# A state-space layer and its ternary feed-forward: the step row through TensorE, the weight sums on VectorE, and another order of the first blocks

### What does this kernel compute?

```python
proj = x @ in_proj_w.T                        # 8512 columns: gate 4096, hs 4096, B 128, C 128, dt 64
gate, hbc, dt = jnp.split(proj, [4096, 8448], axis=-1)
hs, B, C = jnp.split(silu(causal_conv4(hbc) + conv_b), [4096, 4224], axis=-1)
dt = softplus(dt + dt_bias)
# along the tokens, per head (64 heads of 64):
state = state * exp(dt_t * A) + (dt_t * x_t) * B_t
y_t = state . C_t
y = rms_norm((y + D * hs) * silu(gate)) * norm_weight
x = layernorm(x + y @ out_proj_w.T)

def ternary_matmul(x, w): return jnp.matmul(x, jnp.sign(w).T)
xq = activation_quant(rms_norm(x))            # s = 127 / max|x| per token; clip(round(s * x)) / s
p = silu(ternary_matmul(xq, W_g)) * ternary_matmul(xq, W_u)
x = layernorm(x + ternary_matmul(p, W_d))
```

### What does the change do?

Four parts. The step row is made on the chip: VectorE scales the identity by the column of steps (`deq_dg`), TensorE multiplies it by a square of ones, ScalarE copies the result to `deq_row`; the DRAM stores and loads of it are gone. The GpSimd sum of two raw weight tiles (128x2048 bf16) is done by VectorE. B, dt and the hs blocks 0 and 1 of x_prev are computed by quarters of x_prev as these land, with the loads in another order; hs blocks get four buffers in this phase and are transposed up to four blocks late. The relu, exp and mix of the first own block move ahead into blocks 30 and 31, and their loads from block 28 to block 24. The diff, cut to its core:

```diff
+    def hs_of(q):
+        return (hs_v + g_v)[q % 4] if q < NOC else hs_v[q % 2]
+
+
+    XT_AT = {q: [q - 4] for q in range(4, 8)}
+    XT_AT.update({8: [4, 5], 9: [6], 10: [7], 11: [8, 9], 12: [10], 13: [11], 14: [12, 13]})
+    XT_AT.update({q: [q - 1] for q in range(15, NOC)})
...
+    def pe_quarter(t, w, banks, c, key):
+
+        for half in range(2):
+            for kc in range(4 * c, 4 * c + 4):
+                mm = t.matmul(pb[banks + half][:, :], w[:, kc * 128:(kc + 1) * 128],
+                              x_prev[:, kc * T + half * 512: kc * T + (half + 1) * 512],
...
+            if c == 3:
+                mm.then_inc(hf.h, hf.up((key, half)))
...
+    def pe_start(t):
+
+        t.wait_ge(wb_ld.h, wb_ld.at(0))
+        for c in range(3):
+            t.wait_ge(x_ld[0][c].h, x_ld[0][c].at(0))
+            pe_quarter(t, w_b, 4, c, "Bp")
+            if c == 0:
+                t.wait_ge(wr_ld[0].h, wr_ld[0].at(0))
+            pe_quarter(t, wring[0], 0, c, 0)
+            if c == 0:
+                t.wait_ge(wdt_ld.h, wdt_ld.at(0))
+            pe_dt_quarter(t, c)
+            if c == 1:
+                t.wait_ge(wr_ld[1].h, wr_ld[1].at(1))
+                pe_quarter(t, wring[1], 2, 0, 1)
+            if c > 0:
+                pe_quarter(t, wring[1], 2, c, 1)
+        t.wait_ge(x_ld[0][3].h, x_ld[0][3].at(0))
+        pe_quarter(t, wring[0], 0, 3, 0)
+        pe_dt_quarter(t, 3)
+        pe_quarter(t, w_b, 4, 3, "Bp")
+        pe_quarter(t, wring[1], 2, 3, 1)
...
     def pe(t):
+        pe_start(t)
+        pe_hs(t, 2, 0)
+        pe_hs(t, 2, 1)
+        pe_hs(t, 3, 0)
+        pe_hs(t, 3, 1)
         t.wait_ge(c_pool.h, c_pool.at("all"))
-        t.wait_ge(wb_ld.h, wb_ld.at(0))
-        pe_bc(t, "Bp")
-        t.wait_ge(wdt_ld.h, wdt_ld.at(0))
+        t.wait_ge(hs_rd.h, hs_rd.at("Bp"))
         t.wait_ge(hev.h, hev.at(("Bp", 1)))
-        pe_dt(t, 0)
-        pe_hs(t, 0, 0)
-        pe_hs(t, 0, 1)
-        t.wait_ge(hs_rd.h, hs_rd.at("Bp"))
-        t.wait_ge(hev.h, hev.at(("Bp", 0)))
...
         t.wait_ge(c_sp.h, c_sp.at("all"))
...
+        pe_hs(t, 4, 0)
         pe_tot(t, 0)
-        for q in range(1, NOC):
+        pe_hs(t, 4, 1)
+        pe_xt(t, 0)
+        for q in range(5, NOC):
             pe_hs(t, q, 0)
+            if len(XT_AT[q]) > 1:
+                pe_xt(t, XT_AT[q][0])
+                pe_s0(t, XT_AT[q][0] - 1)
             pe_hs(t, q, 1)
             pe_head_tables(t, q)
-            pe_xt(t, q - 1)
-            if q >= 2:
-                pe_s0(t, q - 2)
+            pe_xt(t, XT_AT[q][-1])
+            pe_s0(t, XT_AT[q][-1] - 1)
         pe_hs(t, NOC, 0)
         pe_hs(t, NOC, 1)
...
+    def pe_steps(t, h, bank):
+
+        for c in range(4):
+            t.wait_ge(dgq.h, dgq.at(4 * h + c))
+            mm = t.matmul(pb[bank][:, c * 128:(c + 1) * 128], ones_sq[:], deq_dg[:, c * 128:(c + 1) * 128],
+                          start=(c == 0), stop=(c == 3))
+        mm.then_inc(bcf.h, bcf.up(h))
...
         pe_xq(t, 3)
+        t.wait_ge(xqe.h, xqe.at((2, 1)))
+        pe_steps(t, 0, 1)
...
+            if m == 1:
+                t.wait_ge(dqr.h, dqr.at(0))
...
-        if m in (4, 6):
+        if m == 4:
             t.wait_ge(xqe.h, xqe.at((7, 1)))
+        elif m == 6:
+            t.wait_ge(dqr.h, dqr.at(1))
...
-        for m in range(4, 8):
+        pe_gate_up(t, 4)
+        pe_steps(t, 1, 2)
+        for m in range(5, 8):
             pe_gate_up(t, m)
...
+        elif q == 31:
+            dve_mix(v, 0)
...
         v.wait_ge(c_sp.h, c_sp.at("all"))
+        dve_dt_pre(v, 0)
+        dve_hs(v, 0)
+        dve_dt(v, 0)
         dve_bc(v, "Bp")
-        dve_dt_pre(v, 0)
-        dve_dt(v, 0)
-        dve_hs(v, 0)
+        dve_hs(v, 1)
         dve_bt_cum(v, 0)
         dve_w1(v, 0)
+        dve_hs(v, 2)
...
-        for q in range(1, NOC):
+        dve_hs(v, 3)
+        for q in range(4, 15):
+            for k in XT_AT[q]:
+                dve_xw(v, k)
+                if k > 0:
+                    dve_s0(v, k - 1)
+            dve_hs(v, q)
+            dve_head_tables(v, q)
+        for q in range(15, NOC):
             dve_hs(v, q)
             dve_head_tables(v, q)
             dve_xw(v, q - 1)
-            if q >= 2:
-                dve_s0(v, q - 2)
...
         v.tensor_scalar(col(18), col(18), 127.0, None, ALU.mult).then_inc(ln_v.h, ln_v.up((tt, "sfac")))
+        v.wait_ge(ln_v.h, ln_v.at((tt, "deq")))
+        if tt == 4:
+            v.wait_ge(bcf.h, bcf.at(0))
+        v.tensor_scalar(deq_dg[:, tt % 4 * 128:(tt % 4 + 1) * 128], ident[:], col(19), None,
+                        ALU.mult).then_inc(dgq.h, dgq.up(tt))
...
-        v.wait_ge(deq_ld[jg].h, deq_ld[jg].at(0))
+        v.wait_ge(dqr.h, dqr.at(jg))
...
         v.tensor_sub(b[:, 0:1024], r[1][:, 0:1024], r[1][:, 1024:2048])
         v.tensor_sub(b[:, 1024:2048], r[0][:, 1024:2048], r[0][:, 0:1024])
         v.tensor_add(b[:, 2048:3072], r[0][:, 0:1024], r[1][:, 1024:2048]).then_inc(bsd.h, bsd.up(s))
+        v.tensor_add(b[:, 3072:5120], r[0][:], r[1][:]).then_inc(bsx.h, bsx.up(s))
...
+        elif q >= 4:
+            s.wait_ge(trf.h, trf.at(q - 4))
...
+        s.activation(hs_of(q)[:], u_v[q % 2][:], AF.Silu).then_inc(hs_rd.h, hs_rd.up(q))
...
+        elif q == 30:
+            act_relu(s, 0, 0)
+            act_relu(s, 0, 1)
+        elif q == 31:
+            act_exp(s, 0, 0)
+            act_exp(s, 0, 1)
...
-        act_bc(s, "Bp")
-        act_dt(s, 0)
         act_hs(s, 0, 0)
         act_hs(s, 0, 1)
+        act_dt(s, 0)
+        act_bc_evac(s, "Bp")
+        act_hs(s, 1, 0)
+        act_hs(s, 1, 1)
         act_hs_silu(s, 0)
+        act_bc_silu(s, "Bp")
+        act_hs(s, 2, 0)
+        act_hs(s, 2, 1)
+        act_hs_silu(s, 1)
+        act_hs(s, 3, 0)
+        act_hs(s, 3, 1)
         act_w(s, 0)
-        for q in range(1, NOC):
+        act_hs_silu(s, 2)
+        for q in range(4, 13):
+            act_hs(s, q, 0)
+            act_hs(s, q, 1)
+            act_head_tables(s, q)
+            act_hs_silu(s, q - 1)
+        act_hs_silu(s, 12)
+        for q in range(13, NOC):
...
+    def act_steps(s, h, bank):
+        s.wait_ge(bcf.h, bcf.at(h))
+        s.copy(deq_row[:, h * 512:(h + 1) * 512], pb[bank][:, :]).then_inc(dqr.h, dqr.up(h))
...
     def pool(g):
+        g.dma_start(out=w_b, in_=wbc_d[0]).then_inc(wb_ld.h, wb_ld.up(0, 16))
+        pool_x(g, 0, 0)
+        pool_ring(g, 0)
+        g.dma_start(out=w_dt, in_=wdt_d).then_inc(wdt_ld.h, wdt_ld.up(0, 16))
+        pool_x(g, 0, 1)
+        pool_ring(g, 1)
+        pool_x(g, 0, 2)
+        pool_x(g, 0, 3)
+        pool_ring(g, 2)
+        pool_ring(g, 3)
         g.dma_start(out=ident[:], in_=ident_d).then_inc(c_pool.h, c_pool.up("i", 16))
         g.dma_start(out=mask01[:], in_=cumut_d).then_inc(c_pool.h, c_pool.up("all", 16))
-        g.dma_start(out=w_b, in_=wbc_d[0]).then_inc(wb_ld.h, wb_ld.up(0, 16))
-        for c in range(4):
-            pool_x(g, 0, c)
-        g.dma_start(out=w_dt, in_=wdt_d).then_inc(wdt_ld.h, wdt_ld.up(0, 16))
-        for n in range(4):
...
@@ -1510,16 +1629,6 @@
         for j in range(2):
             g.dma_start(out=raw[s % 3][j][:], in_=w[hc + j]).then_inc(rw_ld[s % 3].h, rw_ld[s % 3].up(s, 16))
 
-    def pool_wsum(g, s):
-
-        g.wait_ge(rsg.h, rsg.at(s))
-        if s < 2:
-            g.wait_ge(r1_st[1].h, r1_st[1].at(NTT - 1))
-        else:
-            g.wait_ge(mfd.h, mfd.at((s - 2, 6)))
-        g.tensor_tensor(bsum[s % 2][:, 3072:5120], raw[s % 3][0][:], raw[s % 3][1][:],
-                        ALU.add).then_inc(bsp.h, bsp.up(s))
-
     def pool_ffn(g):
         g.wait_ge(opu.h, opu.at(25))
...
-            if oc == 28:
+            if oc == 24:
...
         for tt in range(NTT):
-            q.wait_ge(ln_v.h, ln_v.at((tt, "deq")))
-            q.dma_start(out=deq_dram[tt // 4, tt % 4], in_=lst[:, tt * 20 + 19: tt * 20 + 20]
-                        ).then_inc(deq_st[tt // 4].h, deq_st[tt // 4].up(tt, 16))
             sp_r1(q, tt)
-            if tt % 4 == 3:
-                h = tt // 4
-                q.wait_ge(deq_st[h].h, deq_st[h].at(tt))
-                q.wait_ge(xqf.h, xqf.at((3, 1)))
-                q.dma_start(out=deq_row[:, h * 512:(h + 1) * 512],
-                            in_=deq_dram[h].rearrange("c p -> (c p)").partition_broadcast(128)
-                            ).then_inc(deq_ld[h].h, deq_ld[h].up(0, 16))
         for k in range(16, 30):
             q.wait_ge(ppr.h, ppr.at(k))
```

More of the change, by code:

```diff
@@ L92, in build_nc @@
     r1_dram = nc.dram_tensor("r1_dram", [NTT, 128, HID], F32, kind="Internal").ap()
-    deq_dram = nc.dram_tensor("deq_dram", [2, 4, 128], F32, kind="Internal").ap()
     p_dram = nc.dram_tensor("p_dram", [14, 128, 2 * T], BF16, kind="Internal").ap()
@@ L173, in build_nc @@
     deq_row = cv(AR5, 24576, T, F32)
+    deq_dg = cv(AR6, 12288, 512, F32)
     gdb = [cv(AR2, 24576 + i * 2048, 512, F32) for i in range(2)]
@@ L293, in build_nc @@
```

(87 more changed lines are left out.)

### What did one profiled run look like?

The page is one execution under the profiler, slowest core; times in us unless marked ns, Lnnn a source line. Parts: engine busy times, 40 slices in busy tenths (PEclk is TensorE's granted clock), DMA queues, the critical chain, the costliest instruction groups (busy, mean ns, idle before and its releaser), DMA issues.

```text
span 2437.4 us, 36936 instructions; the slowest of 8 cores (2419.4 to 2437.4 us)
## 1 busy us (share of the span) xinstructions
PE 2283.7 (94%) x12576; PEld 1084.3 (44%) x12576; DVE 1546.2 (63%) x2204; ACT 1143.8 (47%) x1540; POOL 437.7 (18%) x461
## 2 busy tenths in 40 slices
PE   3999999999999999991599999999999999999998
PEld 1454545555555544440244444444444444444443
DVE  1656668988999843381379999999999950101104
ACT  1445458988898830022334444444444434232220
POOL 1000000000000010000034444444444421000000
PEclk9999999999999999995799999999999999999999
DMA  9734568888888797469965555555556569756557
GB/s 151 117 55 66 80 111 170 167 167 164 169 162 161 167 190 157 78 48 77 83 96 87 87 87 87 87 96 106 110 100 114 99 133 199 152 87 136 115 96 256
DMA packets 99464, 296.91 MB, mean 122 GB/s; under 512 B 12496, under 2 KB 20944, under 8 KB 97232
## 3 DMA queue, kind: packets, MB, share of 16 engines
q0 software_dynamic: 51024, 177.56, 46.0%
q1 hardware_dynamic: 48256, 117.00, 21.8%
HBM read 439.15 MB, written 32.90 MB: 194 GB/s over the span
## 4 chain that ended last, share of the span: by engine, by line
PE 74%; DVE 10%; issue 5%; ACT 5%; DMA 3%; another core or an unknown queue 3%; DVEq 0%; POOL 0%; ACTq 0%; SPq 0%; POOLq 0%
PE pb L683 27%; PE pb L713 18%; PE pb L328 17%; PE pb L579 8%; DVE AR L729 4%; DMA XT<-x_prev 1%; PE pb L448 1%; DVE AR L1078 1%; DVE AR L862 1%; ACT AR L1184 1%; PE pb L371 1%; ACT AR L1183 1%; DVE AR L1079 1%; DMA deq_dram<-lst 1%
## 5 line engine op out<-in xcount | busy, mean ns | idle before, releaser
L683 PE MATMUL pb<-AR 128*128 128x512 bf16 x3360 | 731.7, 380 | 11.0 <-DVE AR L1079 11.0
L683 PEld LDWEIGHTS pb<-AR 128*128 128x128 bf16 x3360 | 326.9, 98 | 415.8 <-issue 27.3
L328 PE MATMUL pb<-AR 128*128 128x512 bf16 x2048 | 459.0, 380 | 0.0
L729 DVE SCALAR_TENSOR_TENSOR AR<-AR,convw_sb 128x1024 f32<-128x1024 bf16 x192 | 246.6, 1284 | 105.0 <-ACT AR L1184 90.9
L1520 POOL TENSOR_TENSOR AR<-AR 128x2048 bf16<-128x2048 bf16 x60 | 244.1, 4069 | 327.0 <-ACT AR L1391 171.9
L328 PEld LDWEIGHTS pb<-AR 128*128 128x128 bf16 x2048 | 195.7, 98 | 220.9 <-issue 2.2
L1380 ACT ACTIVATE AR<-AR 128x2048 bf16<-128x2048 bf16 x64 | 121.9, 1910 | 258.7 <-DMA AR<-wd 258.7
L328 PE MATMUL pb<-XT,AR 128*128 128x512 bf16 x1024 | 228.2, 381 | 0.0
L579 PE MATMUL pb<-AR,XT 128*128 128x512 bf16 x1024 | 224.0, 381 | 0.0
L713 PE MATMUL pb<-AR,XT 128*128 128x512 bf16 x1024 | 221.8, 379 | 0.3 <-ACT AR L1380 0.3
L713 PE MATMUL pb<-AR 128*128 128x512 bf16 x1024 | 221.7, 379 | 0.0
(11 more groups left out here) (180 smaller groups left out, 2408.1 us busy)
## 6 DMA issues: line engine op xcount, KB each, us to landing
AR<-whs POOLq DMA_DIRECT2D x64, 512.0 KB, 7.4
AR<-ab_dram SPq DMA_DIRECT2D x64, 512.0 KB, 6.4
AR<-wd POOLq DMA_DIRECT2D x64, 512.0 KB, 13.0
AR<-wg POOLq DMA_DIRECT2D x63, 512.0 KB, 8.7
AR<-wu POOLq DMA_DIRECT2D x63, 512.0 KB, 8.8
AR<-wgt POOLq DMA_DIRECT2D x32, 512.0 KB, 6.3
AR<-ea_dram SPq DMA_DIRECT2D x64, 256.0 KB, 7.1
AR<-wop POOLq DMA_DIRECT2D x32, 512.0 KB, 7.4
```

The costliest lines, as they stand in the source:

```text
L328: mm = t.matmul(pb[bank][:, :], w[:, kc * 128:(kc + 1) * 128], x[:, kc * T + half * 512: kc * T + (half + 1) * 512], start=(kc == 0), stop ...
L683: mm = t.matmul(bank_of(s, i)[:, :], w[:, kc * 128:(kc + 1) * 128], x[:, kc * 512:(kc + 1) * 512], start=(kc == 0), stop=(kc == 7))
L729: v.scalar_tensor_tensor(u[:], h[:, k:k + T], convw[:, oc * 4 + k: oc * 4 + k + 1], u[:], ALU.mult, ALU.add).then_inc(tap.h, tap.up((key, k)))
```

### How long did it take before?

| | |
|---|---|
| median of 3 runs | 2443.23 us (2441.43 to 2448.87) |
| the profiled execution: its own time | 2439.15 us |
| its span (slowest core, core 7) | 2437.4 us |
| spans of the eight cores | 2419.4 to 2437.4 us |
| busy on core 7 | TensorE 2283.7 us (94%), VectorE 1546.2 (63%), ScalarE 1143.8 (47%), GpSimd 437.7 (18%) |
| TensorE busy, by stretch of core 7 | 0 to 60 us: 23.7 us; 300 to 700: 394.4; 1105 to 1250: 67.0; 1340 to 1700: 355.9 |
| start of the fifth hs block on TensorE (128x512 products) | 93.0 us |
| last product of the output projection, first of the 60 steps | about 1103 us, about 1247 us |

### Faster or slower?

Faster: a run takes 3.4% less time than it did.

The kernel after the change takes 2362.69 us (median), the kernel before 2444.57 us in the same comparison: a ratio of 0.9661, 95% interval 0.9645 to 0.9678, so 3.4% faster. The profiled execution took 2362.9 us; its cores span 2352.1 to 2361.4 us. The forecast range of 2342 to 2380 us holds the time; 2358 us was the likeliest case. In some executions the cores of one die run at a lower clock and the time is longer (one of the kernel after took 2519.02 us); the times and ratios here leave these out.

What follows compares the result with a forecast made beforehand. TensorE was taken to bound the kernel. Minus 70 (hole), 12 (steps), 4 (start) and 2 us (mix) made 88 us less than 2443, about 2356, shaded to 2358 us; range 2342 to 2380 us.

Steps and rivals of the forecast that it cites:

- The idle hole between the output projection and the 60 steps: TensorE waits there for ScalarE and VectorE; without the 4-byte step stores, weights should land in time: minus 70 us.
- the rival clog: Residual stores, not 4-byte ones, clog the DMA engines; with VectorE also not relieved, about 2470 us; chance of slower 0.02.
- 66 us of TensorE's waits: In the hole after the output projection: of 74.5 us of waits for ScalarE and VectorE, about 66 come back.
- 6 us of matmuls at half clock: On the way out of the hole: about 6 us come back from matmuls that ran at half clock.
- 2 us paid for the new spreading products: In the hole: some 2 us go to the products that make the step row and their waits.
- The 60 steps: VectorE, slowed while GpSimd adds, is just slower than TensorE; without GpSimd it becomes the faster engine: minus 12 us.
- The start: 34.8 us of waits for x_prev get filled, but most returns as a later wait for fifth-block weights: minus 4 us.
- The first mix sooner: The first own block's mix, moved to an earlier place: minus 2 us.
- a shading without a reason: After the sum of terms, the forecast of about 2356 us was shaded to 2358 us.

### Why was the prediction right, and where a step of it missed?

The kernel went from 2444.57 to 2362.69 us; 2358 us was forecast. The main cause of the gain is that the eight stores of the quantization step, 128 packets of 4 bytes each, no longer occupy the DMA engines. Making the row on the chip alone took the kernel before from 2432.52 to 2364.83 us; putting the stores alone back into the kernel after took it to 2429.22 us although nobody read them; the same stores with 512 bytes a packet left it at 2359.4 us.

- **The idle hole between the output projection and the 60 steps, forecast 70 us, was right in cause and size, but not in its parts.** The forecast put ScalarE's late weights down to the 4-byte stores, of whose price no row told. The stretch from the last product of the output projection to the first of the steps went from 140.3 to 67.1 us in the median core and from 143.7 to 67.1 us in core 7. The 1 MB residual stores, the rival clog, landed in 5.0 us once the small ones were gone, 43.4 us before. The 70 was made of 66 us of TensorE's waits, 6 us of matmuls at half clock, and 2 us paid for the new spreading products. On core 7 the waits for ScalarE and VectorE fell from 76.2 to 5.0 us, 71 us, and TensorE was busy for 64.1 us of the stretch before and 61.8 us after, so the clock gave some 2 to 3 us, not 6. The output projection became 2.2 us longer. The Trainium skill, "DMA: Bandwidth & Descriptors", in its table of properties, gives 512 bytes as the least transfer for line rate and says that below this the DMA engine does a read-modify-write. The runs agree with that limit as far as they go: on one chip 4 bytes cost 70 us of the kernel against 512 bytes, and 512 bytes cost nothing that shows. That it is a read-modify-write, no run here shows, nor whether it counts that the 128 small packets of a store lie within the same 512 bytes.
- **The 60 steps, forecast 12 us, were right in mechanism and size.** VectorE paced them. While GpSimd added weights (4.05 us), VectorE's product of two f32 tiles in SBUF (the on-chip memory) took 5.12 us instead of 2.29, and the next wide product 4.27 instead of 2.29; the moved sum costs VectorE 1.22 us a step. That makes 2 x 1.22 - 2.83 - 1.98 = -2.4 us for VectorE in two steps, whereupon TensorE paces the steps: 737.2 to 725.0 us. With the sum given back to GpSimd alone, the steps took 737.2 us again and the kernel 2374.36 us, 15 us over a kernel with the sum on VectorE on the same chip. The Trainium skill, "SBUF — State Buffer", section "Who interferes with whom", says that a VectorE instruction with two SBUF inputs contends with a GpSimd instruction that reads SBUF, and calls the port pair that they share an exclusive lock. The trace agrees: VectorE's product ended 2.2 us after GpSimd's sum, and a VectorE sum with one of its inputs in PSUM kept its 2.48 us beside GpSimd.
- **The start, forecast 4 us faster, was wrong in sign.** The step that failed was that filling the wait for x_prev, the tokens before the core's own, brings in more than the later wait for the fifth block's weights takes. It takes more than all of it: TensorE waits 7 us less for x_prev and 17.8 us anew for those weights, which come behind the same loads as before. The first decayed-state product of the own blocks, by which the end of this phase is measured, stands at 367.8 us instead of 361.5.

  The fifth block itself began 3.6 us sooner, at 89.4 instead of 93.0 us. But in the kernel before, three blocks' transposes and two products with them, 0.45 us each, were done by then, and in the kernel after, none. The first 16 matmuls of 128x512 behind the wait also took 5.38 us where the next 16 took 3.62 us; the granted clock was 0.86 from 40 to 90 us, 0.97 before the change.

  The forecast also left out who stands behind that wait. A small product (the sum of decays over a chunk, `pe_tot`) is issued after the first half of the fifth block, so VectorE idled 23.4 us behind it and fell back with its own work; TensorE then waited 3.5 us for it. TensorE's waits up to 215 us came to 45.0 us before and 53.2 us after. With this product moved ahead of the fifth block they were 45.1 us, the kernel took 2356.09 us, and the first decayed-state product began at 361.5 us: the filled wait gave nothing even then. With the old start put back alone the kernel took 2354.85 us and that product began at 359.5 us.

  The intervals of these two ratios touch that of the change. But on one chip a kernel with the new start and the sooner mix took 2374.36 us and one without them 2364.83 us, otherwise alike, in runs that don't overlap. The start's share of this is 5 to 6 us by the first decayed-state product on that chip, 8 us between chips.
- **The first mix sooner, forecast 2 us faster, gave nothing.** The wait of 3.6 us that it was to remove is gone, but one of 1.5 us (for VectorE) and one of 3.5 us (for ScalarE) came in nearby. The way from the first decayed-state product to the output projection grew from 507.2 to 509.1 us; six kernels with the sooner mix took 508.6 to 509.3 us for it and two without it 507.2 and 507.4 us. It was not run by itself, and why this way is longer stays open.

The sum, on core 7: 88 us were added up (from 2443 us that gives 2355, not the 2356 written, and 2358 was a shading without a reason), 79.2 us came. The start and the mix, forecast at 6 us faster, made the output projection begin 5.7 + 3.4 = 9.1 us later, 15 us off; the hole with the output projection gave 74.4 us instead of 70, the steps 13.9 instead of 12. So the misses partly cancelled, and that the total came within 5 us of the forecast is partly luck.

### What carries over to other kernels?

A DMA's price isn't in its bytes: look for stretches where the DMA engines are busy and move little, and for stores that write a few bytes a partition; a column can be turned into a row on the chip, here by the identity scaled with it and a square of ones, in 1.1 us of TensorE for 512 values. When an engine moves up work to fill a wait, look at the small operations that stand behind the next wait in its order, since other engines may hang on them. An elementwise operation given to GpSimd "for free" can cost VectorE more than doing it: compare the shortest and the usual time of the VectorE instructions beside it.

### What did the runs show of the hardware?

- The price of a 4-byte packet to DRAM. In the kernel with the stores put back, the queue of SyncE took 51.5% of 16 engines over 174 us; without them 19.3% over 106 us. The difference, 1434 - 327 = 1107 us of engine time over 1,024 packets, is about 1.1 us a packet as an estimate. With 512 bytes a packet the same sum gives 358 - 327 = 31 us, 0.03 us a packet.
- This price does not stand in the small packets' own records. By the records of the single packets on core 7, in the same windows, a 4-byte packet of that queue (the 1,024 of the stores and 256 others) took 9 ns in the median, and all of them 48 us; the 8 KB packets of the residual stores, in the same queue, took 1352 ns each (mean) instead of 319, and the 4 KB packets of the weight loads in the other queue 708 ns instead of 396. In a profile the small stores show as slow large ones.
- VectorE doesn't run slower beside GpSimd, it stands: a product of two tiles in SBUF that began during a GpSimd sum took what was left of GpSimd's time plus about its own 2.29 us, in 58 of 58 cases of the kernel before (core 7), while GpSimd kept its 4.05 us. A VectorE sum with one input in PSUM kept its 2.48 us.
- TensorE's granted clock was 0.50, half of full speed (1.2 of 2.4 GHz), while it idled 50 us in the kernel before, and its first gate and up products then took 0.63 us each; some 6 us after its return they took 0.38 us.
